# First stage of a patch-token transformer layer: tokens dealt to the partitions as (image, row half), other load order, reworked tile loop

**Trace summary.** How to read it: one execution, slowest core, us unless ns; L and a number is a source line. 1 busy time by engine, 2 the same in 40 slices (tenths; PEclk the granted TensorE clock), 3 DMA queues, 4 the chain that set the end, 5 groups by cost and what they waited for, 6 DMA issues and landing times. The chain is left out here.

```text
span 660.7 us, 15848 instructions
## 1 busy us (share of the span) xinstructions
PE 575.0 (87%) x4501; PEld 439.0 (66%) x4501; DVE 460.0 (70%) x1568; ACT 299.1 (45%) x752; POOL 292.1 (44%) x500
## 2 busy tenths in 40 slices
PE   3397996999999999958999899999489999999950
PEld 2276775777777777636777687776467777777640
DVE  0567885465556655848899789996647777778883
ACT  0345664565545555633433333342234555544541
POOL 2214444663444234214555445544755445665222
PEclk9598998899999999976999989999879999999985
DMA  8991000210000000010000000000061000000005
GB/s 210 246 229 41 1 0 0 65 49 2 1 0 0 0 0 0 20 48 1 10 16 18 19 16 16 17 16 17 12 127 23 2 1 0 0 0 0 1 1 147
DMA packets 14869, 22.73 MB, mean 34 GB/s; under 512 B 1928, under 2 KB 12768, under 8 KB 14816
## 3 DMA queue, kind: packets, MB, share of 16 engines
q1 hardware_dynamic: 13808, 20.68, 13.3%
q10 hardware_dynamic: 1008, 1.44, 0.9%
HBM read 17.27 MB, written 4.85 MB: 33 GB/s over the span
## 5 line engine op out<-in xcount | busy, mean ns | idle before, releaser
L601 POOL TENSOR_SCALAR kbda<-kTa,kmaska 128x296 f32<-128x296 f32 x120 | 59.0, 516 | 69.1 <-ACT kTa L673 67.7
L601 POOL TENSOR_SCALAR kbdb<-kTb,kmaskb 128x296 f32<-128x296 f32 x120 | 59.1, 514 | 21.4 <-ACT kTb L673 20.0
L1015 POOL TENSOR_TENSOR summed<-summed,scaled 128x256 f32<-128x256 f32 (+1 forms) x57 | 42.6, 748 | 45.9 <-ACT scaled L1052 43.0
L732 PE MATMUL ps<-hT_hi,wqkv_hi 128*128 (+1 forms) x192 | 55.1, 372 | 8.6 <-PEq L62 8.1
L1098 PE MATMUL ps<-we_hi,tT_hi 128*128 128x512 f32 (+1 forms) x152 | 54.1, 438 | 0.0
L371 PE MATMUL ps<-wpg,xT 128*128 128x256 f32 x216 | 53.1, 398 | 0.0
L715 PE MATMUL ps<-kbdb,qTb 128*64 128x296 f32 x256 | 46.0, 437 | 7.5 <-DVE kbdb L812 7.4
L620 POOL TENSOR_TENSOR y<-osbb,y 128x256 f32 (+1 forms) x32 | 23.3, 730 | 61.8 <-DVE osbb L806 52.5
L1098 PE MATMUL ps<-we_hi,tT_lo 128*128 128x512 f32 (+1 forms) x152 | 49.1, 405 | 0.0
L1098 PE MATMUL ps<-we_lo,tT_hi 128*128 128x512 f32 (+1 forms) x152 | 49.0, 404 | 0.0
L732 PE MATMUL ps<-hT_hi,wqkv_lo 128*128 (+1 forms) x192 | 48.4, 337 | 0.0
(11 more groups left out here) (189 smaller groups left out, 1490.1 us busy)
## 6 DMA issues: line engine op xcount, KB each, us to landing
xs<-in_x_dram SPq DMA_DIRECT2D x18, 384.0 KB, 15.6
left<-total SPq DMA_DIRECT2D x37, 64.0 KB, 1.9
h<-in_L_tok_pos_emb_dram SPq DMA_DIRECT2D x6, 384.0 KB, 24.5
y<-left SPq DMA_DIRECT2D x2, 1152.0 KB
out_dram<-y SPq DMA_DIRECT2D x8, 288.0 KB
rawa<-in_L_ffn_W_experts_dram SPq DMA_DIRECT2D x8, 256.0 KB, 2.8
wp<-in_L_tok_W_proj_dram ACTq DMA_DIRECT2D x1, 768.0 KB, 4.4
w_raw<-in_L_ffn_W_qkv_dram SPq DMA_DIRECT2D x1, 768.0 KB, 4.1
```

The lines of the kernel that those rows point to most:

```text
L601: pool.tensor_scalar(kbd[:, r, c, hh, :], kT[:, r, c * GC:(c + 1) * GC], kmask[:, hh:hh + 1], 1.0, ALU.mult, ALU.mult).then_inc(kbd_made, 1)
L732: last = pe.matmul(qkv_bank(i, l), w[:, c, j * P:(j + 1) * P], rhs, start=(m == 0), stop=(m == len(terms) - 1))
L1015: pool.tensor_tensor(summed[0:m2, r, :], src, scaled[0:m2, q, :], ALU.add).then_inc(sumd, 1)
```

**Timings so far.**

| what | value |
|---|---|
| time, median of 3 runs | 660.53 us (659.68 to 662.48) |
| profiled execution: its span, from the first to the last instruction | 660.7 us |
| span of TensorE, VectorE, ScalarE, GpSimd busy | 87%, 70%, 45%, 44% |
| first stage: first product of the attention on TensorE | 116.68 us |
| mean granted TensorE clock, share of full speed, whole span | 0.928 |

**Task.**

```python
patches = x.reshape(b, C, h, P, w, P)
patches = patches.transpose(0, 2, 4, 3, 5, 1).reshape(b, h * w, P * P * C)
z = _layernorm(patches, ln1_g, ln1_b)
z = jnp.einsum('bnp,pe->bne', z, W_proj) + b_proj
z = _layernorm(z, ln2_g, ln2_b)
z = jnp.concatenate([cls, z], axis=1)
h = z + pos_emb
...
h = _layernorm(h + attn(h), axis=-1)
h = _layernorm(h + attn_ffn(h) + moe(h), axis=-1)
```

**Change tried.** Partition 2·b + h now holds image b and row half h. A group of pixels comes in three transfers of 128 partitions instead of six of 64, and group 0 is issued first on SyncE's queue; the projection matrix moves to that queue. The position table is added to the second norm's bias once, on 36 rows, is stored to the scratch tensor `left`, and is broadcast from there. Per tile VectorE takes two instructions for the first statistics instead of three, one reciprocal for both norms, and no addition of the small constant, which ScalarE's square root (one for both norms) takes as its bias. The bias of the projection is added by GpSimd from a copy that ScalarE makes. All 18 tiles and the tail are written out; the last step stands six slots behind the first instead of five. Weight transposes move to slots 3 to 5, and the class token's transpose ahead of the loop. In the experts' stage the views of the transposed tiles are permuted on read or write, and a tile is stored in one transfer instead of two.

```diff
--- before.py
+++ after.py
@@ -106,7 +106,7 @@
-    return ap.rearrange("p (c h b) -> p c h b", c=DC, b=B)
+    return ap.rearrange("p (c b h) -> p c h b", c=DC, b=B)
...
+        STATS, NORM, PROJ, ZBIAS, LN2, TURN, SPLIT = 0, 1, 2, 3, 4, 5, 6
+        SLOTS = NPT + SPLIT
+
+        def tile(l, lag):
+
+            n = l - lag
+            return 0 <= n < NPT, n, n % 2
+
+        def roots(l):
+
+            return l % 2, slice(0 if l < NPT else 1, 2 if l >= LN2 else 1)
...
-            return range(2 * l, 2 * l + 2) if l < 4 else ()
+            return {3: range(0, 2), 4: range(2, 5), 5: range(5, 8)}.get(l, ())
...
+            def pixels(hp):
                 for c in range(CH):
-                    for h2 in range(2):
-                        r0 = PATCH * (2 * hp + h2)
-                        sp.dma_start(xs[B * h2:B * h2 + B, hp, c, :],
-                                     a["x"][:, c, r0:r0 + PATCH, :].rearrange("b r q -> b (r q)")).then_inc(in_x[hp], 16)
-                if hp == 0:
-                    for j, name in enumerate(("wq", "wk", "wv", "wo")):
-                        sp.dma_start(w_raw[:, j, :, :], a[name].rearrange("(c p) n -> p c n", p=P)).then_inc(in_w, 16)
-                for h2 in range(2):
-                    s = 1 + 2 * GRID * hp + GRID * h2
-                    sp.dma_start(h[B * h2:B * h2 + B, hp * GRID * D:(hp + 1) * GRID * D],
-                                  a["pos"][0, s:s + GRID, :].rearrange("s d -> (s d)").partition_broadcast(B)
-                                  ).then_inc(in_pos[hp], 16)
+                    r0 = 2 * PATCH * hp
+                    sp.dma_start(xs[:, hp, c, :], a["x"][:, c, r0:r0 + 2 * PATCH, :].rearrange(
+                        "b (h r) q -> b h (r q)", h=2)).then_inc(in_x[hp], 16)
+
+            def places(hp):
+                s0 = 1 + 2 * GRID * hp
+                sp.dma_start(h[:, hp * GRID * D:(hp + 1) * GRID * D],
+                             a["left"][0, s0:s0 + 2 * GRID, :].rearrange("(h w) d -> h (w d)", h=2).partition_broadcast(B)
+                             ).then_inc(in_pos[hp], 16)
+
+            pixels(0)
+            sp.dma_start(wp[:, :, :, :],
+                         a["w_proj"].rearrange("(h p c) n -> p h (c n)", h=2, c=CH).rearrange(
+                             "p h (c n) -> p h c n", c=CH)).then_inc(in_wp, 16)
+            sp.wait_ge(posb_made, 1)
+            sp.dma_start(a["left"][0, 1:NPOS, :], posb[:, :]).then_inc(pos_stored, 16)
+            for row, name in ((bp_row, "b_proj"), (g2_row, "ln2_g"), (bo_row, "bo")):
+                sp.dma_start(row[:, :], a[name].partition_broadcast(P)).then_inc(in_rows, 16)
+            sp.wait_ge(pos_stored, 16)
+            places(0)
+            for j, name in enumerate(("wq", "wk", "wv", "wo")):
+                sp.dma_start(w_raw[:, j, :, :], a[name].rearrange("(c p) n -> p c n", p=P)).then_inc(in_w, 16)
+            pixels(1)
+            places(1)
+            pixels(2)
+            places(2)
...
+            pool.wait_ge(in_pos36, 32)
+            pool.tensor_tensor(posb[:, :], pos36[:, :], b2_36[:, :], ALU.add).then_inc(posb_made, 1)
...
+            for f in (4, 5):
+                out, raw, col = gain_of(f)
+                pool.tensor_scalar(out, raw, col, 1.0, ALU.mult, ALU.mult).then_inc(gain[2], 1)
+            pool.wait_ge(in_rows, 48)
+
+            for l in range(SLOTS + 1):
+                on, n, r = tile(l, ZBIAS)
+                if on:
+                    if n == 0:
+                        pool.wait_ge(zb_made, 1)
+                    wait(pool, zrawd, n + 1)
+                    wait(pool, t1d, n - 1)
+                    pool.tensor_tensor(zs[:, r, :], zraw[:, r, :], zbias[:, :], ALU.add).then_inc(zsd, 1)
...
+            act.dma_start(pos36[:, :], a["pos"][0, 1:NPOS, :]).then_inc(in_pos36, 16)
+            act.dma_start(b2_36[:, :], a["ln2_b"].partition_broadcast(NPOS - 1)).then_inc(in_pos36, 16)
+            act.dma_start(rows4[0:2, :], a["ln1_g"].rearrange("(h f) -> h f", h=2)).then_inc(in_b, 16)
+            act.dma_start(rows4[2:4, :], a["ln1_b"].rearrange("(h f) -> h f", h=2)).then_inc(in_b, 16)
+            act.dma_start(rows12[0:2, :], a["bq"].rearrange("(c p) -> c p", p=P)).then_inc(in_b, 16)
+            act.dma_start(rows12[2:4, :], a["bk"].rearrange("(c p) -> c p", p=P)).then_inc(in_b, 16)
+            act.dma_start(rows12[4:6, :], a["bv"].rearrange("(c p) -> c p", p=P)).then_inc(in_b, 16)
+            act.dma_start(rows12[6:12, :], a["b_qkv"].rearrange("(c p) -> c p", p=P)).then_inc(in_b, 16)
...
+            for l in range(SLOTS + 1):
+                on, n, r = tile(l, PROJ)
+                if on:
                     wait(act, xT_ps, n + 1)
                     wait(act, z_ps, n - 1)
                     act.activation(xT[:, r, :], xT_bank(r), ACT.Copy).then_inc(xTd, 1)
...
+                on, n, r = tile(l, NORM)
+                if on:
+                    wait(act, nmud, n + 1)
+                    wait(act, xT_ps, n - 1)
+                    src = xs[:, n // GRID, :, :].rearrange("p c (y w q) -> p (c y) w q", w=GRID, q=PATCH)
+                    act.activation(xn[:, r, :].rearrange("p (y q) -> p y q", q=PATCH), src[:, :, n % GRID, :],
+                                   ACT.Identity, bias=nmu[:, r:r + 1], scale=rstd[:, r, 0:1]).then_inc(xnd, 1)
+                if l < NPT + LN2:
+                    r, both = roots(l)
+                    wait(act, aggr, min(l + 1, NPT))
+                    wait(act, aggr2, l - LN2 + 1)
+                    wait(act, rsd, l - 1)
+                    act.activation(sd[:, r, both], mv[:, r, both, 1], ACT.Sqrt, bias=eps[:, :]).then_inc(sdev, 1)
+                if l == NORM:
+                    act.wait_ge(cols_sb, 2)
+                    act.wait_ge(in_wp, 16)
+                    for f in (0, 1):
+                        out, raw, col = gain_of(f)
+                        act.activation(out, raw, ACT.Copy, scale=col).then_inc(gain[0], 1)
+                on, n, r = tile(l, SPLIT)
+                if on:
                     wait(act, h_ps, n + 1)
...
+                    if n == 0:
+                        act.wait_ge(cls_lo, 1)
+                    wait(act, hlo, n - 1)
                     act.activation(hraw[:, r, :], h_bank(r), ACT.Copy).then_inc(hrawd, 1)
...
+                    act.activation(tile_cols(hT_hi, n // GRID, n % GRID), by_tile(h_bank(r)), ACT.Copy).then_inc(hhi, 1)
+                for n in weights_of(l):
+                    act.wait_ge(wT_ps, n + 1)
+                    act.activation(turned(n)[0], w_bank(n), ACT.Copy).then_inc(wT_hi, 1)
+                on, n, r = tile(l, ZBIAS)
+                if on:
+                    wait(act, z_ps, n + 1)
+                    wait(act, zsd, n - 1)
+                    act.activation(zraw[:, r, :], z_bank(r), ACT.Copy).then_inc(zrawd, 1)
...
+            pe.wait_ge(cls_made, 1)
+            for c in range(DC):
+                last = pe.transpose(h_bank(0)[:, c * B:(c + 1) * B], hcls_sum[:, c * P:(c + 1) * P], ident[0:B, 0:B])
+            last.then_inc(cls_ps, 1)
...
+            dve.memset(eps[:, :], EPS).then_inc(eps_made, 1)
+            dve.wait_ge(in_cls, 32)
+            dve.tensor_tensor(hcls_sum[:, :], hcls[:, 0, :], hcls[:, 1, :], ALU.add).then_inc(cls_made, 1)
...
+            for l in range(SLOTS):
+                now, n, r = tile(l, STATS)
+                z, m, q = tile(l, LN2)
+                if now:
+                    if n % GRID == 0:
+                        dve.wait_ge(in_x[n // GRID], 16 * CH)
+                    wait(dve, aggr, n - 1)
+                    src = xs[:, n // GRID, :, :].rearrange("p c (y w q) -> p (c y) w q", w=GRID, q=PATCH)
+                    rows = CH * PATCH // 2
+                    for k in range(2):
+                        dve.bn_stats(stat[:, r, 6 * k:6 * k + 6], src[:, rows * k:rows * (k + 1), n % GRID, :]
+                                     ).then_inc(statd, 1)
+                if z:
+                    wait(dve, zsd, m + 1)
+                    wait(dve, aggr2, m - 1)
+                    dve.bn_stats(stat2[:, q, :], zs[:, q, :]).then_inc(stat2d, 1)
+                if now:
+                    wait(dve, statd, 2 * n + 2)
+                    wait(dve, nmud, n - 1)
+                    dve.bn_aggr(mv[:, r, 0, :], stat[:, r, :]).then_inc(aggr, 1)
+                if z:
+                    wait(dve, stat2d, m + 1)
+                    wait(dve, t1d, m - 1)
+                    wait(dve, sdev, l - 1)
+                    dve.bn_aggr(mv[:, q, 1, :], stat2[:, q, :]).then_inc(aggr2, 1)
+                if z:
+                    if m == 0:
+                        dve.wait_ge(in_rows, 48)
+                    wait(dve, aggr2, m + 1)
+                    wait(dve, hnd, m - 1)
+                    dve.scalar_tensor_tensor(out=t1[:, q, :], in0=zs[:, q, :], scalar=mv[:, q, 1, 0:1],
+                                             in1=g2_row[:, :], op0=ALU.subtract, op1=ALU.mult).then_inc(t1d, 1)
```

(160 more changed lines are left out.)

157 lines of the change are left out of this document (19 added, 138 removed).

**Outcome.** The kernel now needs 2.8% less time.

The changed kernel takes 642.28 us (642.0 to 643.13, 4 runs), the kernel before 661.06 us (659.68 to 662.48, 4 runs): a ratio of 0.9718, with a 95% interval of 0.9699 to 0.9737. The predicted time was 647.5 us, with a range of 639 to 656 us.

A forecast was written before the change was run, and what follows sets the result against it. The first stage ends at a barrier, so its savings should reach the end nearly whole, with TensorE needing about 3.5 us a tile; 9 + 4 + 2.5 - 2 - 1 = 12.5 us saved gave 647.5 us, range 639 to 656 us.

The forecast's parts named there:

- the tail: End of the first stage, last product to attention: one slot more, a copy and a GpSimd addition lose 2 us of 10.85.
- the second wait: First stage, wait for pixel groups 1 and 2 at 52.01 us: waiting one by one, tile 6 later, returns about 4 us.
- The start: Tile 0, pixels issued first, weight transposes no longer ahead: statistics near 17 us, projection near 24 us, 9 us earlier.
- later weights: First stage: the weights, loaded later, cost perhaps 1 us.
- The steady stretch: First stage at 3.77 us a tile, TensorE needing about 3.5: 0.2 us saved for each of some 12 tiles, 2.5 us.
- The other stages: Stages after the first: should not move, as the single store and permuted views lie beside a busy TensorE.

**Why the prediction was right, and which terms were not.**

**The main cause.** The time fell from 661.06 to 642.28 us, and at least 16 us of that lie in the first stage: the attention's first product on TensorE, which ends the stage, comes at 99.88 us in place of 115.88 and 116.68 us (two profiles of the kernel before). Taken in this order, half of it is the written-out loop: with nothing else changed the kernel before, its loop written out, takes 650.8 us and starts the attention at 108.06 us, and most of that is one wait. With the loop written out but pixel groups 1 and 2 still waited for together at tile 6, it takes 658.54 us. The other half is the earlier start and VectorE's lighter work: the changed kernel with the order of its weight transposes, the width and the order of its loads, and VectorE's work all put back starts the attention at 107.89 us and takes 651.44 us. The two kernels, one built from each end, meet within 0.2 us, which is less than the 0.8 us between the two profiles of the kernel before; so what is left between them, such as the position table added once, has no net effect on the stage that could be seen.

**Faster, by more than forecast.** The prediction gave 647.5 us with a sum of 12.5 us and a range of 639 to 656 us; 18.8 us were measured, and 642.28 us lies in the lower half of the range. The direction, and the argument that the stage ends at a barrier so that its gain reaches the end, held. The sizes were in part luck: only the piece around the second wait came near its forecast, and errors in both directions partly cancelled: up to tile 3 the stage gained 6.1 us where 9 - 1 = 8 us were forecast, from tile 3 to tile 5, around the second wait, 4.8 us for 4 (the wait by itself is worth more, see below), from tile 5 to tile 17 6.2 us for 2.5, and the tail lost 0.3 us for 2.

**The start, 9 us forecast less 1 us for later weights.** The first projection came 10.8 us earlier (32.75 to 21.98 us), but by tile 3, past the moved weight transposes, 6.1 us were left. Of the 4.7 us lost on the way, 2.2 us lie from tile 1 to tile 3, where the transposes wait for VectorE; this is the term put at 1 us. The other 2.5 us lie from tile 0 to tile 1 and are no part of the forecast: the product that makes the projection's bias, 2.75 us of TensorE, used to run at 8.88 us while TensorE waited for pixels, and now stands behind tile 0's products at 26.27 us. No run moves it alone, so whether its place could be won back is open. The reason given for the late start was right: with the weights alone put back ahead of the tiles TensorE waited until 20.69 us for them, the first projection came 5.9 us later and the kernel took 645.14 us.

**What the prediction did not see in the loads.** It counted on the pixels being issued first. That order alone is worth 1.5 us of the stage (643.94 us with the old order, in runs that overlap those of the changed kernel); the width counts for more. With transfers of 64 partitions in the new order the rate in 20 to 30 us fell from 418 to 257 GB/s, with the transfer engines as busy, the attention started 3.6 us later and the kernel took 645.42 us. Inside that stretch the rate is 323 GB/s while 128-partition weights land and 218 GB/s once only transfers of 64 partitions are left. The Trainium skill, page "SBUF — State Buffer", section "Door 1: The DMA port swizzle (why `[64,N]` ≈ `[32,N]`)", says that partitions 0 to 63 reach only half of the 16 ports through which transfers enter SBUF, and all 128 reach all of them; the ratio of 418 to 218, 1.9, agrees with that.

**The second wait, 4 us forecast.** The wait was named rightly and sized by its own length. Measured by itself, it costs 7.7 us by the medians (658.54 against 650.8 us), and 6.2 us by one profile of each kernel; the rest of what these profiles differ by lies ahead of the wait, at the start. In them the piece from tile 3 to tile 5 is 4.05 us longer with the wait (11.72 against 7.67 us), and the three tiles after it take 13.66 us in place of 11.35 us: TensorE, which the wait left without work for 2.02 us ahead of its next transposes, does the products of the next tile in 4.97 us in place of 2.84 us, and its granted clock reads 0.53 of full speed from 56 to 60 us and 0.62 from 60 to 64 us, near the lower of its two levels (1.2 of 2.4 GHz), and 1.00 from 64 us on. In that execution the idle stretch was paid for a second time. This is not the rule: in the two profiles of the kernel before, with the same wait, these products took 3.50 us at 0.60 from 56 to 60 us, and 2.84 us at 1.00.

**The steady stretch, 2.5 us forecast.** From tile 5 to tile 17 the changed kernel gains 6.2 us. The pace of 3.77 us was read from a single pair of tiles, the fastest of them; over nine tiles it is (102.93 - 67.06) / 9 = 3.99 us. TensorE's need was estimated at 3.5 us and the changed kernel runs at 3.47 us a tile without a wait for another engine on TensorE. Between them, the kernel before with its loop written out runs at (94.33 - 56.50) / 10 = 3.78 us, and the changed kernel with VectorE's work put back at 3.72 us: about 0.2 us a tile belong to the loop and about 0.25 us to VectorE. The gain here was thus put at less than half its size, which is the largest single error of the sum.

**VectorE's work was undervalued.** Put back alone it moved the attention to 106.84 us, 7.0 us later (648.42 us), more than the steady pace can explain: 3.9 us of it are there by tile 3. In tiles 1 to 3 VectorE also makes the low parts of eight weight tiles, and TensorE's waits for them there grew from 1.82 and 0.89 us to 2.81 and 2.18 us. Taken one by one the four parts (order of the weight transposes, width of the loads, order of the loads, VectorE's work) are worth 3.2, 3.6, 1.5 and 7.0 us, together only 8.0 us; with the weights back in slots 0 to 3, tile 3 is projected at 45.69 us even with everything else put back, hardly later than the 44.78 us with VectorE's work alone. Parts that meet on one path may not be added.

**The tail, 2 us forecast as a loss.** It grew by 0.3 us, from 10.85 to 11.16 us. The chain of one tile got longer by a copy and GpSimd's addition; with VectorE's old work, where both fall away, the tail is 10.91 us, so hardly more than that hangs on them at the end of the stage.

**The other stages, no change forecast.** Between the first profiles of the two kernels they differ by 544.02 - 540.52 = 3.5 us, most of it in the experts' stage (178.65 against 176.33 us). The unedited kernel's second profile has 176.57 us there, and 540.8 us in all stages after the first; the kernel before with its loop written out has 176.32 us in the experts' stage. So the old stage can run as fast as the one with the permuted views and the single store, as forecast. The kernel before with the joint wait kept shows 178.96 us again. What lengthens that stage in some executions, and whether the change makes that rarer, is open; and so is the rest of the measured gain, about 2 us, which no experiment ties to a line of the change.

**What to carry to other kernels.**

A hardware loop whose body waits once for all its later inputs puts the last transfer on the path of the first iteration: here one such wait cost 6 to 8 us, about twice what VectorE's saved work brought in the steady stretch (about 3 us). When work is moved off the start, look at what else stood there: a product that had run for nothing while TensorE waited for pixels came to stand between the first two tiles, at 2.5 us. Read a pace over many tiles, not from one pair, and size a stall by where the following tiles stand, not by its own length. When several parts of a change meet on one path, put them back together as well as one by one, and build one kernel from each end: if they meet, what is left between them has no net effect that could be seen.

**What the runs showed of the hardware.**

With the transfer engines busy all the time, transfers of 128 partitions moved 418 GB/s from 20 to 30 us. Transfers of 64 partitions moved 230 and 231 GB/s in the kernel before and 223 and 224 GB/s in the changed kernel with its loads split (30 to 40 and 40 to 50 us, where no others are left); the 252 and 257 GB/s of these two from 20 to 30 us have 128-partition weights among them.

VectorE's `t` (two SBUF inputs, 128x256) got slower although its work did not change: 416 ns on average in the kernel before, 959 ns in the changed one. In the timeline of the changed kernel it begins inside GpSimd's subtraction and lasts until 0.28 us after that has ended:

```profile
70.52 0.74 POOL L293 TENSOR_TENSOR hT_lo<-hraw,hT_hi 128x256 fp32r<-128x256 f32 x1
70.58 0.96 DVE L462 SCALAR_TENSOR_TENSOR t<-zs,mv,g_row 128x256 f32<-128x256 f32 x1
```

The groups of that line, in the kernel before (60 to 100 us) and in the changed one (45 to 85 us), with columns of line, operation, shapes, count, busy time, mean ns, idle time before:

```profile
L446 DVE SCALAR_TENSOR_TENSOR t<-zs,mv,g_row 128x256 f32<-128x256 f32 x10 | 4.2, 416 | 0.0
```

```profile
L462 DVE SCALAR_TENSOR_TENSOR t<-zs,mv,g_row 128x256 f32<-128x256 f32 x12 | 11.5, 959 | 0.4
```

With VectorE's old work, where GpSimd has one operation a tile fewer, the mean was 484 ns. The same is seen in the kernel before, too: beside GpSimd's addition to the position table (1.27 us from 57.18 us) a `t` that began at 57.55 us took 1.19 us and ended 0.29 us after it. The Trainium skill, page "SBUF — State Buffer", section "🔬 SBUF: two separate sides", says that a VectorE operation with two SBUF inputs and a GpSimd operation that reads SBUF take turns on a shared pair of ports, each holding it for its whole instruction; the two lines above agree. In the steady stretch it cost no time, since TensorE ran there without a wait, but `t` gave back about half a microsecond a tile of what VectorE was freed of.

ScalarE's table load of 1.28 us stood at 5.77 us in the kernel before, while the pixels were still on their way; in the changed kernel it stands at 14.14 us, between the first statistics and the first square root, where the first tile waits for it. No run moved it alone, so what it costs is open.
